# A new beginning for a fused cross-attention and expert kernel: loads on one queue, earlier clears, table and PE warm-up, and the projection bias moved to GpSimd

## Chip, core and metric

The kernel runs on one core of one Trainium2 chip. The metric is the device time of one execution in microseconds (us). Engines are named PE (TensorE), PEld (its weight loads), DVE (VectorE), ACT (ScalarE), POOL (GpSimd) and SP (SyncE, which here only issues DMAs). SPq, ACTq are the DMA issues of SP and ACT.

## What is computed

The input x has 32 blocks of 128 tokens and 256 features. Each block attends over its own context block with 16 heads of 16 features; keys and values are the same context. Then each token goes through one of eight experts, chosen by the largest router logit.

```python
def xattn(x, c, w_proj, b_proj):          # x already layer-normed, c is both keys and values
    scores = einsum('bthd,bshd->bhts', q * s, k * s)
    out = einsum('bhts,bshd->bthd', softmax(scores), v).reshape(B, T, W)
    return out @ w_proj.T + b_proj
x = x + xattn(layernorm(x), ctx, w_proj, b_proj)
...
logits = xf @ Wr.T + br
expert_idx = argmax(logits, axis=-1)
h = relu(einsum('td,efd->etf', xf, W1) + b1[:, None, :])
y = einsum('etf,edf->etd', h, W2) + b2[:, None, :]
x = x + y[expert_idx, arange(tokens)]     # xf is layernorm(x), 256 -> 1024 -> 256
```

## The kernel before, in words

The program is one software pipeline over step numbers -7 to 57. Every engine runs its own list, written by a function `step(s)` that is called for each number; `s.has(lag)` says whether the block `b = s.number - lag` exists, and `s.has_tile(lag)` the same for the 39 expert tiles, which begin at step 16 (`LEAD`). Within a step the order of the calls in the source is the order on the engine, and semaphores tie the engines together. Nothing is reordered by a scheduler.

One attention block passes these stages. SP loads x (`x_sb`, lag -7) and the keys (`k_t`, lag -3). DVE takes the statistics of x (lag -6, L696, L717, L726), POOL the inverse root and the shift (`rs1` L358, `nm1` L339), ACT writes the normed block into `q_pad` (L398, lag -4). PE turns it (four transposes by `turn`, L450, into the PSUM bank called mixed), ACT copies it to `q_t` (L418). PE multiplies queries and keys (`pairings`, L458, 16 heads, into the bank called scores; rows of the trace name the operands in reverse, so `scores<-k_t,q_t` is the first product and `scores<-q_t,k_t` the second). DVE reduces the row maximum (`smax`, L817, 128x2048), PE turns it (L555), DVE adds it into `q_t` (L805), and PE repeats the product in transposed form with the maximum subtracted, the second product. ACT takes the exponential (`p_t`, L408), PE multiplies with the values (L490), ACT copies, PE turns back, DVE normalizes to `o_sb`, PE turns once more, ACT copies to `o_t`, and PE projects: the bias matmul L516 and two L518 matmuls into the bank mixed. DVE adds the block of x once more (`xr_sb`, loaded by SP at lag 1) and writes `row` (L739, lag 2). Layer norm, router and choice of expert follow (lags 2 to 5), and POOL scatters the rows to a DRAM buffer `routed` (L364). The bank scores is one for both products, so the first product of the next block waits for the exponential, and the maximum for that product.

The projection bias reaches the bank mixed through PE: `b_proj_parts` holds b_proj as three bf16 parts in its first three rows (made at the start by eight DVE instructions in `prepare`, L645 to L659), and a bf16 matmul with ones adds their sum. The small constants (`cst`: identity, masks, the lane numbers, the exponent -0.5) come in one load, the five weight and bias loads are issued by ACT, and PE starts only when all of them and `prepare` are done (`consts_in`, `consts_set`).

## Time and profile before

| what | value |
|---|---|
| median of 3 runs | 565.48 us (564.66 to 566.49) |
| the profiled execution | 565.83 us, span of its trace 564.0 us |
| busy share of the span | PE 90%, PEld 79%, DVE 51%, ACT 44%, POOL 23% |
| DMA | 88.54 MB, 157 GB/s on average |
| TensorE granted clock over the span | 0.992 of 2.4 GHz |

The span is what the trace covers; 1.8 us of the execution lie around it. A share is an average over stages. There are three: a start, attention alone up to step 15, and then attention and expert tiles together, with tiles alone at the end.

### The profile page before, as it was taken

How to read it: one execution, taken by the hardware profiler on the slowest of the kernel's cores; microseconds unless marked ns; L12 is line 12 of the kernel's file. 1: busy time of each engine (PE TensorE's matmuls, PEld its weight loads, DVE VectorE, ACT ScalarE, POOL GpSimd, SP SyncE). 2: the span in 40 equal slices, each digit the busy share in tenths (PEclk: the TensorE clock that was granted, in tenths of full speed). 3: DMA queues.
4: the chain of work that ended last, by engine and by line, in shares of the span. 5: the costliest groups of instructions: out<-in, count | busy, mean ns of one | idle time of the engine just before them, and what ended most of it. 6: DMA issues, size and time to landing. Idle time of an engine off the chain costs nothing.

```text
span 564.0 us, 16280 instructions
## 1 busy us (share of the span) xinstructions
PE 505.9 (90%) x5791; PEld 446.9 (79%) x5791; DVE 290.4 (51%) x1392; ACT 250.6 (44%) x576; POOL 130.5 (23%) x245
## 2 busy tenths in 40 slices
PE   1678889988899999999999999998999999999993
PEld 0566777776788888888888888887999999999992
DVE  5557877788755554555544555343444444433210
ACT  2246666666545554544454444533333333333330
POOL 3102333333222222222222222222221111111111
PEclk9999999999999999999999999998999999999998
DMA  4555566659724444444444433333457555555500
GB/s 107 150 177 165 173 191 188 180 195 299 259 91 147 155 152 152 153 152 152 144 142 143 144 123 124 117 124 105 163 181 246 199 181 179 183 182 182 176 1 0
DMA packets 38014, 88.54 MB, mean 157 GB/s; under 512 B 5677, under 2 KB 24624, under 8 KB 32816
## 3 DMA queue, kind: packets, MB, share of 16 engines
q1 hardware_dynamic: 32976, 77.85, 43.1%
q0 software_dynamic: 3408, 8.66, 4.0%
q10 hardware_dynamic: 1552, 1.00, 0.6%
q8 instruction: 48, 0.79, 0.6%
q14 instruction: 30, 0.25, 0.1%
HBM read 77.58 MB, written 10.82 MB: 157 GB/s over the span
## 4 chain that ended last, share of the span: by engine, by line
PE 80%; DVE 9%; ACT 6%; issue 3%; DMA 1%; ACTq 0%; POOL 0%; DVEq 0%; POOLq 0%
PE second L476 25%; PE hidden L466 18%; PE scores L458 13%; PE scores L466 7%; DVE smax L817 7%; PE mixed L518 5%; ACT hid L389 4%; PE mixed L450 3%; PE weighed L490 3%; PE weighed L450 2%; PE mixed L516 1%; DVE row L739 1%; DMA b_sb<-in_b_cols 1%; ACT o_t L428 1%; ACT p_t L408 1%
## 5 line engine op out<-in xcount | busy, mean ns | idle before, releaser
L476 PE MATMUL second<-w_sb,hid 128*128 x624 | 150.1, 384 | 3.0 <-ACT t_nt L434 1.7
L476 PEld LDWEIGHTS second<-w_sb,hid 128*128 128x128 f32 x624 | 113.1, 191 | 20.0 <-issue 7.6
L389 ACT ACTIVATE hid<-hidden,b_now 128x128 f32<-128x128 f32 x220 | 62.9, 369 | 127.8 <-PE hidden L466 124.3
L466 PE MATMUL hidden<-t_nt,w_now 128*128 128x128 f32 x880 | 108.6, 277 | 0.0
L466 PEld LDWEIGHTS hidden<-t_nt,w_now 128*128 128x128 f32 x880 | 104.2, 192 | 2.8
L350 POOL DMA_INDIRECT out<-t_out,t_id x39 | 39.5, 1014 | 188.5 <-DVE t_id L813 188.5
L817 DVE TENSOR_REDUCE smax<-scores 128x16 f32<-128x2048 f32 x32 | 73.3, 2291 | 16.5 <-PE scores L458 16.5
L408 ACT ACTIVATE p_t<-scores 128x2048 f32<-128x2048 f32 x32 | 60.1, 1879 | 38.7 <-PE scores L458 38.7
L739 DVE TENSOR_TENSOR row<-mixed,xr_sb 128x256 f32<-128x256 f32 x32 | 13.6, 425 | 96.5 <-PE mixed L518 96.5
L364 POOL DMA_INDIRECT routed<-row,spot_i x32 | 32.9, 1029 | 85.0 <-DVE spot_i L705 85.0
L458 PEld LDWEIGHTS scores<-q_t,k_t 32*128 32x128 f32 x1024 | 32.8, 190 | 22.5 <-issue 22.5
L458 PE MATMUL scores<-q_t,k_t 32*128 32x128 f32 x1024 | 38.5, 287 | 13.0 <-DVE smax L817 13.0
L389 ACT ACTIVATE hid<-scores,b_now 128x128 f32<-128x128 f32 x92 | 26.3, 368 | 48.6 <-PE scores L466 45.4
L335 POOL TENSOR_TENSOR row<-ve,cst 128x1 f32<-128x1 f32 x32 | 18.2, 569 | 125.4 <-DVE ve L771 125.4
L490 PE MATMUL weighed<-p_t,v_one 128*17 128x128 f32 x1024 | 35.0, 278 | 11.7 <-ACT o_t L428 11.7
L466 PEld LDWEIGHTS scores<-t_nt,w_now 128*128 128x128 f32 x368 | 44.5, 192 | 1.0
L466 PE MATMUL scores<-t_nt,w_now 128*128 128x128 f32 x368 | 44.8, 275 | 0.0
L812 DVE TENSOR_TENSOR t_out<-second,t_res 128x256 f32<-128x256 f32 x39 | 16.4, 420 | 54.8 <-PE second L476 54.5
L458 PE MATMUL scores<-k_t,q_t 32*128 32x128 f32 x1024 | 40.3, 297 | 1.6 <-ACT p_t L408 1.6
L458 PEld LDWEIGHTS scores<-k_t,q_t 32*128 32x128 f32 x1024 | 33.9, 199 | 7.5 <-issue 5.3
L490 PEld LDWEIGHTS weighed<-p_t,v_one 128*17 128x17 f32 x1024 | 26.1, 98 | 16.3 <-issue 15.8
L394 ACT ACTIVATE pv_t<-weighed 128x512 f32<-128x512 f32 x32 | 19.1, 597 | 36.6 <-PE weighed L490 36.6
(109 smaller groups left out, 669.4 us busy)
## 6 DMA issues: line engine op xcount, KB each, us to landing
w_now<-in_w_rows SPq DMA_DIRECT2D x39, 1024.0 KB, 5.4
k_t<-in_ctx_heads SPq DMA_DIRECT2D x32, 256.0 KB, 3.0
w_sb<-in_w_chunks SPq DMA_DIRECT2D x16, 512.0 KB, 5.0
t_in<-routed SPq DMA_DIRECT2D x39, 136.0 KB, 2.1
v_one<-in_ctx_rows SPq DMA_DIRECT2D x32, 136.0 KB
x_sb<-in_x SPq DMA_DIRECT2D x32, 128.0 KB, 2.3
xr_sb<-in_x SPq DMA_DIRECT2D x32, 128.0 KB
b_sb<-in_b SPq DMA_DIRECT2D x1, 1024.0 KB, 8.1
```

What stands on the lines that cost most here:

```text
L350: pool.indirect_dma_start(out=out_rows, out_offset=bass.IndirectOffsetOnAxis(ap=t_id[i % 2][:, 0:1], axis=0), in_=t_out[i % 2][:, :], in_o ...
L364: pool.indirect_dma_start(out=routed, out_offset=bass.IndirectOffsetOnAxis(ap=spot_i[b % 4][:, 0:1], axis=0), in_=row[b % 4][:, :], in_off ...
L389: act.activation(hid[i % 2][:, n, :], src[:, c, :], ACT.Relu, bias=b1_now[i % 2][:, n:n + 1]).then_inc(hid_read, 1)
L408: act.activation(p_t[:, :, :], bank_s[:, :, :], ACT.Exp, scale=SCALE).then_inc(exp_done, 1)
L450: last = pe.transpose(bank[:, first + P * c:first + P * c + P], part, ident)
L458: last = pe.matmul(bank_s[:, PER * j + g, :], left[rows, g, :], right[rows, g, :], start=True, stop=True)
L466: last = pe.matmul(bank[:, c, :], w1_now[i % 3][:, k, f:f + P], t_nt[i % 2][:, k, :], start=(k == 0), stop=(k == KC - 1))
L476: last = pe.matmul(bank_y[:, 0:D], hid[i % 2][:, n, :], w2, start=(n == 0), stop=(n == FC - 1))
L490: last = pe.matmul(bank_v[32 * j:32 * j + DH + 1, P * g:P * g + P], v_one[b % 2][:, h, :], p_t[:, h, :], start=True, stop=True)
L518: last = pe.matmul(bank_m[:, 0:D], o_t[:, c, :], w_proj_sb[:, c, :], start=False, stop=(c == KC - 1))
L739: dve.tensor_tensor(r2[:, 0:D], bank_m[:, 0:D], xr_sb[b2_ % 2][:, :], ALU.add).then_inc(x2_done, 1)
L817: dve.tensor_reduce(smax[:, :, DH:DH + PER], bank_s[:, :, :].rearrange("p (j g) s -> p j g s", j=GROUPS), AX.X, ALU.max).then_inc(row_max, 1)
```

## The change

- SP issues a fixed list of loads first: x of block 0, the first 155 columns of `cst`, x and k of the next blocks alternating, with the five weight and bias loads and the last 128 columns of `cst` (the mask `before`, which only the router needs) between them. ACT issues none of them any more. The keys of blocks 0 to 3 are no longer issued from within the steps.
- DVE clears `q_pad`, `smax` and the bank weighed as its first work, and sets `ones_bf`. What is left of `prepare` (three small copies) moves to step 1. The eight instructions that split b_proj are gone, and with them the matmul L516 of each block.
- POOL adds `b_proj_sb` to `xr_sb` in each step (L389 of the changed kernel), and DVE waits for that (`xr_ready`) where it waited for the load.
- ACT runs an exponential on one column as its first work.
- PE runs 56 matmuls of 128x128 on `ones_bf` into the bank second before anything else, and waits for the weights and masks only ahead of the first projection, in step 2.

```diff
-for _name, _n in (("ident", P), ("before", P), ("taken_first", E), ("given_first", E), ("expert", E),
-                  ("lane", 1), ("power", 1), ("round", 1), ("part0", 1), ("part1", 1), ("part2", 1)):
+for _name, _n in (("ident", P), ("taken_first", E), ("given_first", E), ("expert", E),
+                  ("lane", 1), ("power", 1), ("round", 1), ("before", P)):
...
+            def load_x(b):
+                sp.dma_start(x_sb[b % 4][:, :], x_rows[b * P:b * P + P, :]).then_inc(x_in[b % 4], 16)
+            def load_k(b):
+                sp.dma_start(k_t[b % 4][:, :, :].rearrange("p g s -> p (g s)"),
+                             ctx_heads[b * P:b * P + P, :]).then_inc(k_in[b % 4], 16)
+            load_x(0)
+            sp.dma_start(cst[:, 0:FIRST_CONSTS], consts[:, 0:FIRST_CONSTS]).then_inc(cst_in, 16)
+            load_x(1)
+            load_k(0)
+            load_x(2)
+            load_k(1)
+            load_x(3)
+            sp.dma_start(b_proj_sb[:, :], spread(b_proj, 0, P)).then_inc(consts_in, 16)
+            load_k(2)
+            sp.dma_start(w_proj_sb[:, :, :], w_proj_t.rearrange("(c p) n -> p c n", p=P)).then_inc(consts_in, 16)
+            sp.dma_start(cst[:, FIRST_CONSTS:CONST_WIDTH], consts[:, FIRST_CONSTS:CONST_WIDTH]).then_inc(mask_in, 16)
+            sp.dma_start(wr_sb[:, :, :], wr_t.rearrange("(c p) n -> p c n", p=P)).then_inc(consts_in, 16)
+            sp.dma_start(b_r_sb[:, :], spread(b_r, 0, P)).then_inc(consts_in, 16)
+            sp.dma_start(b1_sb[:, :, :], b1_cols).then_inc(consts_in, 16)
+            load_k(3)
...
-                if s.has(-7):
+                if s.has(-7, 4):
                     b = s.item(-7)
-                    if b >= 4:
-                        sp.wait_ge(norm1, b - 3)
-                    sp.dma_start(x_sb[b % 4][:, :], x_rows[b * P:b * P + P, :]).then_inc(x_in[b % 4], 16)
-                    if b == 0:
-                        sp.dma_start(cst[:, :], consts).then_inc(cst_in, 16)
-                if s.has(-3):
+                    sp.wait_ge(norm1, b - 3)
+                    load_x(b)
+                if s.has(-3, 4):
                     b = s.item(-3)
-                    if b >= 4:
-                        sp.wait_ge(shifted_done, b - 3)
-                    sp.dma_start(k_t[b % 4][:, :, :].rearrange("p g s -> p (g s)"),
-                                 ctx_heads[b * P:b * P + P, :]).then_inc(k_in[b % 4], 16)
+                    sp.wait_ge(shifted_done, b - 3)
+                    load_k(b)
...
+                if s.has(1):
+                    b = s.item(1)
+                    if b == 0:
+                        pool.wait_ge(consts_in, CONSTS_IN)
+                    pool.wait_ge(xr_in[b % 2], 16 * (b // 2 + 1))
+                    pool.tensor_tensor(xr_sb[b % 2][:, :], xr_sb[b % 2][:, :], b_proj_sb[:, :], ALU.add).then_inc(xr_ready, 1)
...
-            act.dma_start(b_proj_sb[:, :], spread(b_proj, 0, P)).then_inc(consts_in, 16)
-            act.dma_start(w_proj_sb[:, :, :], w_proj_t.rearrange("(c p) n -> p c n", p=P)).then_inc(consts_in, 16)
-            act.dma_start(wr_sb[:, :, :], wr_t.rearrange("(c p) n -> p c n", p=P)).then_inc(consts_in, 16)
-            act.dma_start(b_r_sb[:, :], spread(b_r, 0, P)).then_inc(consts_in, 16)
-            act.dma_start(b1_sb[:, :, :], b1_cols).then_inc(consts_in, 16)
+            act.wait_ge(warm_set, 1)
+            act.activation(warm[:, :], warm[:, :], ACT.Exp)
...
+            pe.wait_ge(warm_set, 2)
+            for _ in range(WARM_UP):
+                pe.matmul(bank_y[:, 0:P], ones_bf[:, :], ones_bf[:, :], start=True, stop=True)
             pe.wait_ge(cst_in, 16)
-            pe.wait_ge(consts_in, CONSTS_IN)
             pe.wait_ge(consts_set, CONSTS_SET)
...
+                    if b == 0:
+                        pe.wait_ge(consts_in, CONSTS_IN)
+                        pe.wait_ge(masks_set, MASKS_SET)
                     pe.wait_ge(o_read, b + 1)
                     if s.has(4):
                         pe.wait_ge(logits_read, s.item(4) + 1)
                     else:
                         pe.wait_ge(q_read, s.item(-2) + 1)
-                    pe.matmul(bank_m[:, 0:D], ones_bf[:, :], b_proj_parts[:, :], start=True, stop=False)
                     for c in range(KC):
-                        last = pe.matmul(bank_m[:, 0:D], o_t[:, c, :], w_proj_sb[:, c, :], start=False, stop=(c == KC - 1))
+                        last = pe.matmul(bank_m[:, 0:D], o_t[:, c, :], w_proj_sb[:, c, :], start=(c == 0), stop=(c == KC - 1))
...
+            dve.memset(warm[:, :], 0.0).then_inc(warm_set, 1)
+            dve.memset(ones_bf[:, :], 1.0).then_inc(warm_set, 1)
+            for p in range(2):
+                dve.memset(q_pad[p][:, :, :, DH:ROWS], 0.0).then_inc(consts_set, 1)
+            dve.memset(smax[:, :, :], 0.0).then_inc(consts_set, 1)
+            dve.memset(bank_v[:, :], 0.0).then_inc(consts_set, 1)
             def prepare():
 
-                for p in range(2):
-                    dve.memset(q_pad[p][:, :, :, DH:ROWS], 0.0).then_inc(consts_set, 1)
-                dve.memset(smax[:, :, :], 0.0).then_inc(consts_set, 1)
-                dve.memset(bank_v[:, :], 0.0).then_inc(consts_set, 1)
-                dve.memset(ones_bf[:, :], 1.0).then_inc(consts_set, 1)
+                dve.wait_ge(mask_in, 16)
                 dve.wait_ge(cst_in, 16)
-                dve.tensor_copy(before[:, :], const("before")).then_inc(consts_set, 1)
-                dve.tensor_copy(taken[:, :], const("taken_first")).then_inc(consts_set, 1)
+                dve.tensor_copy(before[:, :], const("before")).then_inc(masks_set, 1)
+                dve.tensor_copy(taken[:, :], const("taken_first")).then_inc(masks_set, 1)
                 dve.tensor_copy(given[:, :], const("given_first")).then_inc(pick, 1)
                 dve.wait_ge(consts_in, CONSTS_IN)
...
-                split, rest, kept = sem("split"), o_sb[:, :, :].rearrange("p h d -> p (h d)"), xr_sb[1][:, :]
-                dve.tensor_copy(b_proj_parts[:, :], b_proj_sb[:, :]).then_inc(split, 1)
-                dve.wait_ge(split, 1)
-                dve.tensor_tensor(rest, b_proj_sb[:, :], b_proj_parts[:, :], ALU.subtract).then_inc(split, 1)
-                dve.tensor_scalar(kept, b_proj_parts[:, :], const("part0"), None, ALU.mult).then_inc(split, 1)
-                dve.wait_ge(split, 3)
-                dve.tensor_copy(b_proj_parts[:, :], rest).then_inc(split, 1)
-                dve.wait_ge(split, 4)
-                dve.scalar_tensor_tensor(out=kept, in0=b_proj_parts[:, :], scalar=const("part1"), in1=kept,
-                                         op0=ALU.mult, op1=ALU.add).then_inc(split, 1)
-                dve.tensor_tensor(rest, rest, b_proj_parts[:, :], ALU.subtract).then_inc(split, 1)
-                dve.wait_ge(split, 6)
-                dve.scalar_tensor_tensor(out=kept, in0=rest, scalar=const("part2"), in1=kept,
-                                         op0=ALU.mult, op1=ALU.add).then_inc(split, 1)
-                dve.wait_ge(split, 7)
-                dve.tensor_copy(b_proj_parts[:, :], kept).then_inc(consts_set, 1)
-
             def step(s):
-                if s.number == -5:
+                if s.number == 1:
...
-                    dve.wait_ge(xr_in[b2_ % 2], 16 * (b2_ // 2 + 1))
+                    dve.wait_ge(xr_ready, b2_ + 1)
```

On ACT, the very beginning of the program, before:

```order
L377 DMA b_proj_sb<-in_b_proj 128x256
L378 DMA w_proj_sb<-in_w_proj_t 128x2x256
L379 DMA wr_sb<-in_wr_t 128x2x8
L380 DMA b_r_sb<-in_b_r 128x8
L381 DMA b_sb<-in_b_cols 128x64
L398 ACT_TABLE_LOAD
L398 ACTIVATE q_pad<-x_sb,nm,rs 128x4x4x16 x2
```

and the same place of the changed kernel:

```order
L409 ACT_TABLE_LOAD
L409 ACTIVATE warm<-warm 128x1
L426 ACTIVATE q_pad<-x_sb,nm,rs 128x4x4x16 x2
L446 ACTIVATE q_t<-mixed 128x512
L426 ACTIVATE q_pad<-x_sb,nm,rs 128x4x4x16
```

The table load stands ahead of the first `q_pad` in both, but no longer behind that instruction's wait for POOL.

On DVE, from its first instruction to the statistics of block 1, before:

```order
L696 BN_STATS st<-x_sb 128x6
L717 BN_AGGR mv<-st 128x2
L726 TENSOR_SCALAR ve<-mv 128x1
L634 MEMSET q_pad 128x16x16 x2
L635 MEMSET smax 128x128
...
L645 CAST b_proj_parts<-b_proj_sb 128x256
...
L659 CAST b_proj_parts<-xr_sb 128x256
L696 BN_STATS st<-x_sb 128x6
```

and now:

```order
L663 MEMSET warm 128x1
L664 MEMSET ones_bf 128x128
L666 MEMSET q_pad 128x16x16 x2
L667 MEMSET smax 128x128
L668 MEMSET weighed 128x512
L714 BN_STATS st<-x_sb 128x6
L735 BN_AGGR mv<-st 128x2
L744 TENSOR_SCALAR ve<-mv 128x1
L714 BN_STATS st<-x_sb 128x6
```

The statistics of block 1 stand right behind those of block 0.

On PE, the projection of block 0 in step 2, before:

```order
L458 MATMUL scores<-q_t,k_t 128x128 x16
L516 MATMUL mixed<-b_proj_parts,ones_bf 128x256
L518 MATMUL mixed<-w_proj_sb,o_t 128x256 x2
L450 MATMUL weighed<-cst,pv_t 128x128 x4
L450 MATMUL mixed<-cst,q_pad 128x128 x4
```

and now:

```order
L488 MATMUL scores<-q_t,k_t 128x128 x16
L550 MATMUL mixed<-w_proj_sb,o_t 128x256 x2
L480 MATMUL weighed<-cst,pv_t 128x128 x4
L480 MATMUL mixed<-cst,q_pad 128x128 x4
L587 MATMUL hidden<-cst,smax 128x128
```

One row is gone in each block and the rest keeps its order.

## Rows read from the trace of the kernel before

**Rows 1.** The page, part 4: the chain that ended last, shares of the span by engine.

```profile
PE 80%; DVE 9%; ACT 6%; issue 3%; DMA 1%; ACTq 0%; POOL 0%; DVEq 0%; POOLq 0%
```

**Rows 2.** The chain in order of time, 0 to 60 us: start, us, what.

```profile
2.71 4.99 DMA b_sb<-in_b_cols
...
10.68 0.43 DVE st L696
...
14.86 2.07 PE scores L458 x32
16.95 2.30 DVE smax L817
...
28.38 2.14 PE scores L458 x32
...
32.98 1.21 PE scores L458 x32
```

**Rows 3.** The timeline, 0 to 30 us: start, us, engine, line, [idle before <-releaser].

```profile
5.06 0.43 DVE L696 BATCH_NORM_STATS2 st<-x_sb 128x6 f32<-128x256 f32 x1 [5.06 <-DMA x_sb<-in_x]
...
6.83 0.65 POOL L358 TENSOR_TENSOR rs<-ve,cst 128x1 f32<-128x1 f32 x1
...
7.93 1.28 ACT L398 ACT_TABLE_LOAD   x1 [7.93 <-POOL nm L339]
...
9.23 0.60 ACT L398 ACTIVATE q_pad<-x_sb,nm,rs 128x256 f32<-128x256 f32 x1
...
11.02 1.08 PE L450 MATMUL mixed<-cst,q_pad 128*128 128x128 f32 x4 [11.02 <-DVE b_proj_parts L659]
...
12.52 0.55 POOL L358 TENSOR_TENSOR rs<-ve,cst 128x1 f32<-128x1 f32 x1
...
13.46 0.55 POOL L358 TENSOR_TENSOR rs<-ve,cst 128x1 f32<-128x1 f32 x1
...
13.77 1.09 PE L450 MATMUL mixed<-cst,q_pad 128*128 128x128 f32 x4 [1.67 <-ACT q_t L418]
```

**Rows 4.** The timeline, 62 to 92 us: attention alone, parts of two steps.

```profile
64.62 0.33 SPq L299 DMA_DIRECT2D xr_sb<-in_x  x1
...
66.73 0.54 POOL L358 TENSOR_TENSOR rs<-ve,cst 128x1 f32<-128x1 f32 x1
...
70.40 0.28 PE L516 MATMUL mixed<-b_proj_parts,ones_bf 128*128 128x256 bf16 x1
...
70.52 1.03 PE L518 MATMUL mixed<-w_proj_sb,o_t 128*128 128x256 f32 x4
...
70.59 1.06 POOL L364 DMA_INDIRECT routed<-row,spot_i  x1 [3.33 <-DVE spot_i L705]
...
72.16 0.63 PE L450 MATMUL mixed<-cst,q_pad 128*128 128x128 f32 x4 [0.17 <-DVE row L739]
...
72.97 0.57 POOL L335 TENSOR_TENSOR row<-ve,cst 128x1 f32<-128x1 f32 x1 [1.31 <-DVE ve L771]
...
74.15 0.54 POOL L358 TENSOR_TENSOR rs<-ve,cst 128x1 f32<-128x1 f32 x1
```

**Rows 5.** Window in the shared stage: length, busy PE, PEld, DVE, ACT, POOL, granted clock, DMA.

```profile
200.00:230.00 30.00, 28.03 (x340) 24.43 (x340) 16.05 (x80) 14.57 (x34) 7.78 (x14) 1.00 0.47 148
```

**Rows 6.** DMA issues, 0 to 8 us: tile, queue, count, KB each, us to landing.

```profile
cst<-in_consts SPq DMA_DIRECT2D x1, 143.0 KB, 4.7
```

**Rows 7.** Landing of the loads of x issued in 0 to 20 us.

```profile
DMA to landing us min/median/max: 2.0/3.5/5.0
```

**Rows 8.** All matmuls of line L516: ns min/median/max, first and last start.

```profile
L516 PE MATMUL mixed<-b_proj_parts,ones_bf x32: 272/283/417, 40.9 to 390.0; 128*128 128x256 bf16 x32
```

**Rows 9.** PE's timeline around 386 us.

```profile
385.06 0.42 PE L450 MATMUL second<-cst,t_n 128*128 128x128 f32 x2
387.15 3.04 PE L476 MATMUL second<-w_sb,hid 128*128 x8 [1.67 <-ACT t_nt L434]
```

**Rows 10.** Window behind that gap, columns as in group 5.

```profile
388.00:390.00 2.00, 2.00 (x7) 1.34 (x6) 0.00 (x0) 0.00 (x0) 0.00 (x0) 0.50 0.93 367
```

More of the change, by code:

```diff
@@ L149, in build @@
         b_proj_sb = sb("b_proj_sb", [P, D], F32)
-        b_proj_parts = sb("b_proj_parts", [P, D], BF16)
         w_proj_sb = sb("w_proj_sb", [P, KC, D], F32)
@@ L203, in build @@
         tile_expert = sb("tile_expert", [P, TILES], I32)
+        warm = sb("warm", [P, 1], F32)
         w1_now = [sb(f"w1_now{i}", [P, KC, F], F32) for i in range(3)]
@@ L214, in build @@
         t_out = [sb(f"t_out{i}", [P, D], F32) for i in range(2)]
-        cst_in, consts_in, consts_set = sem("cst_in"), sem("consts_in"), sem("consts_set")
+        cst_in, mask_in, consts_in = sem("cst_in"), sem("mask_in"), sem("consts_in")
+        consts_set, masks_set, pad_set, warm_set = sem("consts_set"), sem("masks_set"), sem("pad_set"), sem("warm_set")
         b2_in, w2_in, spare_written = sem("b2_in"), sem("w2_in"), sem("spare_written")
@@ L243, in build @@
         CONSTS_IN = 16 * 5
-        CONSTS_SET = 9
+        CONSTS_SET = 4
+        MASKS_SET = 2
+        FIRST_CONSTS = CONST_WIDTH - P
+        WARM_UP = 56
         NUMBERS = 9
@@ L325, in _ @@
             pool.wait_ge(number_set, 5)
-            pool.memset(pad[:, D:D + 1], NOWHERE).then_inc(consts_set, 1)
+            pool.memset(pad[:, D:D + 1], NOWHERE).then_inc(pad_set, 1)
             for p in range(4):
@@ L839, in constants @@
     put("round", 4 * P)
-    for part in range(3):
-        put(f"part{part}", (lane == part)[:, None])
     return t
```

3 lines of the change are left out of this document (2 added, 1 removed).

## The prediction

> **What bounds the kernel now.** I read the chain of work that ended last first, then its pieces in order of time at the start, then the timeline of all engines there, then one step of each later stage. The chain is 80% PE, 9% DVE, 6% ACT [rows 1]. It has almost no DMA in it, and no stage waits for an absolute time: what the start loses, every later step carries to the end, and what it gains as well. So two things can change the time: when the first blocks get through, and what a step costs.
>
> At the start the chain runs through the last of the loads that ACT issues (`b_sb`, landed at 7.70), the split of the bias on DVE that waits for it, the statistics of block 1 at 10.68, which stand behind that split, and on to the first product at 14.86 and the first `smax` at 16.95 [rows 2]. Beside it the timeline shows that block 0 was ready much earlier: x had landed at 5.06, POOL took the root at 6.83, ACT spent 1.28 us on its table at 7.93 while it was waited for, `q_pad` was done at 9.83, and PE turned it at 11.02 only because `b_proj_parts` was the last thing it waited for [rows 3].
>
> In the attention stage a step takes 7.42 us (POOL's root L358 at 66.73 and again at 74.15; the chain is first product, `smax`, second product, projection, L739, the transposes, first product). L516 starts at 70.40 and L518 at 70.52; then DVE's L739 is what the transposes at 72.16 waited for [rows 4]. In the shared stage PE is busy 28.03 of 30 us [rows 5]: there PE bounds by itself.
>
> **The start, part by part.** First the arrival of `cst`, which POOL needs. It was issued at 1.18 and took 4.7 us [rows 6], so 5.88; POOL's root began 0.95 later, at 6.83, behind the small writes into `row` [rows 3]. Now 155 of 286 columns come, with nothing of ACT's queue between them. No row shows this load. The bounds are no gain (5.88) and the best landing of an early load of x, 2.0 us [rows 7], which gives 3.2. I take 3.6 us to landing, near the median of 3.5 [rows 7]: 4.8, a gain of 1.1. The statistics of block 0 have to keep up, so x must land by 4.7 where it landed at 5.06; with 3.5 us behind its issue at 0.74 it lands at 4.2.
>
> POOL's root then starts at 5.75 and the normed block on ACT 1.10 later, at 6.85 (7.93 less 6.83 [rows 3]), without the table: it was loaded in the first microseconds, and the whole trace shows one load for Identity, Copy, Exp and Relu, so an exponential brings in all. The table would have made it 1.30 later. Done after 0.60, turned from 7.55. The warm-up may still be running: L516 keeps the next matmul waiting 0.12 us for 256 columns at 2.4 GHz [rows 4], so 56 matmuls of 128 columns are 3.4 us at that clock and 6.7 at 1.2 GHz; begun at about 1.1 they end between 4.5 and 7.8. That costs 0.2 us at worst.
>
> Block 1 follows one POOL round later, 0.94 us (12.52 to 13.46 [rows 3]): `q_pad` at 7.79. ACT copies `q_t` of block 0 behind it and behind the transposes, which end at 8.63 at 1.2 GHz: from 8.7 to 9.28. PE turns block 1 from 9.42, 0.14 behind that copy as before. Before this was 13.77 [rows 3]; so 4.35 us are gained, and with the intervals behind it unchanged (first product 1.09 later, `smax` another 2.09) the first `smax` starts at 12.6 instead of 16.95 [rows 2]. 3.25 of these need no faster landing. The keys of block 0 are the fourth load, issued at about 2.1; even at the worst 5.0 us [rows 7] they land at 7.1, ahead of 10.5.
>
> The initial clears (some 1.5 us of DVE) now lie in its wait for x, idle until 5.06 [rows 3]; without that cover they would cost their 1.5 us. The three copies left of `prepare` sit in step 1, where DVE waits for PE's transposes; uncovered they would cost 0.3. The fifteen loads on SP end at about 7.6 (0.45 each); the next one waits for `norm1` of block 0, at 7.45, so it is delayed by nothing to speak of.
>
> **The clock.** The granted clock reads 1.00 from the first row on, but the durations do not agree: four transposes took 1.08 and 1.09 us at the start [rows 3] and 0.63 later [rows 4], a product 2.07 and 2.14 us until 28.38 and 1.21 at 32.98 [rows 2]. So PE ran at 1.2 GHz up to about 30 us, and the record starts later than that. Were it at 2.4 GHz throughout, turn 0 would give 0.45, turn 1 0.5, and the first product 0.9; behind the first `smax` three more products are 0.93 shorter each: 4.7 us in all. But the raised clock must survive gaps. At 385.48 PE had done small matmuls, sat idle for 1.67 us, and ran eight large ones from 387.15 in 3.04 us [rows 9], with a granted clock of 0.50 from 388 on [rows 10]. Here PE would idle about 1.7 us between the two turns' ends and the product's start, then over 2 us in each `smax` of 2.30. I take it that the clock falls in them, and that the warm-up pays for turn 0 and half of turn 1: 0.6 us; bounds 0 and 4.7.
>
> The Trainium skill (TensorE: Matmul & The Clock Gate, "Why this matters for your kernels") says that gaps of PE have to be longer than any of these to bring the clock down. By that rule the time would be that of the first rival below. The trace disagrees: 1.67 us went before the fall at 388.
>
> **The bias.** L516 ran 32 times, from 40.9 to 390.0 us, 0.28 us each [rows 8], but overlapped: L518 starts 0.12 behind it [rows 4]. That is what PE gets back, in attention alone because L518, L739 and the transposes follow one another, and in the shared stage because PE is the bound. 32 x 0.12 = 3.8 us. The bounds are half of it, if waits of the shared stage take their part back, and 32 x 0.21, if the whole step between products had to be counted: 1.9 and 6.7.
>
> POOL pays with one add of 128x256 with two inputs. No row shows it; POOL's adds of one column take 0.57 us [rows 4] and DVE's statistics of the same 128x256 take 0.43 [rows 3], so below lies about 0.6, above perhaps 2; I take 0.8. The block of x is issued at 64.62, lands by 69.6 at the slowest [rows 4, 7], and the add stands between the root at 66.73 (done 67.27) and the scatter at 70.59, before which POOL sat idle for 3.33 us [rows 4]. DVE wants the result one and a half steps later. So it costs nothing; if the cover were gone it would cost up to 0.8 us a step. Behind it wait the scatter and, in the next round, L335 with 1.31 us of slack [rows 4].
>
> **Sum.** 4.35 + 0.6 + 3.8 = 8.8 us off the profiled execution of 565.83: 557.0. The median of the runs is 0.35 lower than that execution, well inside what the clock's luck makes of it, and I leave 557.0.
>
> **Rivals.**
> - The clock stays up through the start (chance 0.22). For it: PE is fed in bursts and nothing in the first 30 us of the trace shows a fall. Against it: the fall behind 386 us [rows 9, 10]. Instead of 0.6 the clock gives 4.7: 552.9.
> - The time moves by the start alone, with late landings (0.12): `cst` at 5.88 as before, the clock's 0.6 lost behind the warm-up's own end, L516 worth 1.9. 3.25 + 1.9 = 5.2: 560.7. For it speaks that the first list asks for k of four blocks, 256 KB each, on top of x and the constants.
> - The change does not do what it says (0.02): the loads are in effect the bound, block 1 is held until about 13, and only L516 counts; 562 to 565.
> - Slower (0.04): POOL becomes late. From the point where its add ends after 71.9 (the scatter's 70.59 plus the slack of 1.31), an add of 4.6 us, L335 and L339 slip, ACT's normed block with them, and PE waits for it in its order. Each microsecond beyond costs 32 in all; at 5 us the 0.4 beyond are 13, so 565.8 - 8.8 + 13 = 570. An add that long is eight times POOL's one-column add, and only that speaks against it.
> - The forecast: 0.60.
>
> **How the numbers follow.** The range takes in the forecast with its bounds and most of both neighbours: 552.8 to 560.8. A measurement of this kernel tells about 0.3%, 1.7 us, from no change. Faster by more than that is all but the slow case and part of the last but one: 0.94; same 0.02; slower 0.04.
>
> **What would show it.** In the new profile the table load stands at about 1 us on ACT; 56 matmuls stand on PE from 1.1 us; the first transposes of `q_pad` start near 7.6, the first `smax` near 12.6, or near 11 and the next products at 1.2 us each if the clock held. From 40 us on a step is 7.30 us instead of 7.42. POOL's adds show under 1 us and its idle time before the scatter some 2.5 instead of 3.33. I am wrong if the first `smax` is not 3 to 6 us earlier, if the steps keep their 7.42, or if DVE's L739 waits for POOL.

## The result, and the profile after

| what | before | after |
|---|---|---|
| median of the runs | 565.18 us (563.81 to 566.49, 20 runs) | 561.54 us (559.62 to 565.37, 20 runs) |
| the profiled execution | 565.83 us, span 564.0 us | 562.2 us, span 560.4 us |
| granted clock over the span | 0.992 | 0.979 |

The ratio is 0.9937 [0.9926, 0.9948]: the change is worth 3.6 us. The prediction had 8.8 us and a range of 552.8 to 560.8; the measured time lies 0.7 us above it. The chain by engine answers to [rows 1] and tells nothing of this:

```profile
PE 79%; DVE 9%; ACT 5%; issue 3%; SPq 1%; DMA 1%; POOL 0%; DVEq 0%; POOLq 0%; ACTq 0%
```

The timeline of the changed kernel, 0 to 16 us (start, us, engine, line, [idle before <-releaser]), answers to [rows 3]:

```profile
0.74 1.28 ACT L409 ACT_TABLE_LOAD   x1 [0.74 <-PEq L891]
...
1.09 4.82 PE L473 MATMUL second<-ones_bf 128*128 128x128 bf16 x56 [1.09 <-DVE ones_bf L664]
...
2.76 0.43 DVE L714 BATCH_NORM_STATS2 st<-x_sb 128x6 f32<-128x256 f32 x1 [0.44 <-DMA x_sb<-in_x]
...
3.58 0.10 POOL L351 MEMSET pad<- 128x1 f32 x1 [2.35 <-DMA cst<-in_consts]
...
5.50 0.60 ACT L426 ACTIVATE q_pad<-x_sb,nm,rs 128x256 f32<-128x256 f32 x1 [3.26 <-POOL nm L364]
...
6.24 0.63 PE L480 MATMUL mixed<-cst,q_pad 128*128 128x128 f32 x4 [0.33 <-ACT q_pad L426]
...
8.21 1.17 PE L488 MATMUL scores<-k_t,q_t 32*128 32x128 f32 x32
...
8.34 2.95 SPq L269 DMA_DIRECT2D x_sb<-in_x  x4
...
12.53 0.43 DVE L714 BATCH_NORM_STATS2 st<-x_sb 128x6 f32<-128x256 f32 x1 [3.23 <-DMA x_sb<-in_x]
...
13.28 2.28 DVE L835 TENSOR_REDUCE smax<-scores 128x16 f32<-128x2048 f32 x1
...
15.62 0.48 PE L587 MATMUL hidden<-cst,smax 128*128 128x128 f32 x1 [5.65 <-DVE smax L835]
```

The beginning went better than forecast. x of block 0 landed 2.0 us after its issue, `cst` 2.3 us after, and the first product stood at 8.21 where the prediction's intervals had put it at 10.5 (12.6 less 2.09). But it ended at 9.4, and the first `smax` started at 13.28. In DVE's list it stands behind the statistics of block 4, whose x was issued as the sixteenth load, at 8.34. The chain in order of time, 0 to 40 us, answers to [rows 2]:

```profile
8.34 4.17 DMA x_sb<-in_x
12.53 0.44 DVE st L714
...
13.37 2.21 DVE smax L835
...
16.09 2.07 PE scores L488 x32
...
20.62 2.12 PE scores L488 x32
...
24.70 2.14 PE scores L488 x32
...
29.29 1.21 PE scores L488 x32
```

Ahead of this piece the chain holds nothing but SP's issues. From here the pattern is that of [rows 2], 3.7 us earlier, with three products at 2.1 us each behind the first `smax`. The windows of the changed kernel (length, busy PE, PEld, DVE, ACT, POOL, granted clock, DMA, as in [rows 5]) show why they are slow:

```profile
12.00:14.00 2.00, 0.00 (x0) 0.00 (x0) 1.40 (x4) 0.00 (x0) 0.55 (x1) 1.00 0.96 272
14.00:16.00 2.00, 0.38 (x1) 0.18 (x1) 1.97 (x3) 0.60 (x1) 0.27 (x1) 0.64 0.38 150
16.00:18.00 2.00, 2.00 (x33) 1.80 (x32) 0.86 (x3) 0.00 (x0) 0.82 (x2) 0.50 0.22 72
...
28.00:30.00 2.00, 1.19 (x36) 0.89 (x32) 1.94 (x6) 1.08 (x2) 0.00 (x0) 0.95 0.09 31
```

PE did nothing from 9.97, where its third turn ended, to 15.62. Within that the granted clock fell to 0.50, that is 1.2 GHz, and it stayed there till 28. So the 56 warm-up matmuls had raised the clock (turns of 0.63 us, a product of 1.17), and the wait for a load gave it back. The Trainium skill (TensorE: Matmul & The Clock Gate, "Why this matters for your kernels") warns that an idle gap of PE between bursts of matmuls brings the clock down; this one, of 5.65 us, agrees with it.

A step of attention alone, timeline 62 to 84 us, answers to [rows 4]:

```profile
65.21 0.73 POOL L389 TENSOR_TENSOR xr_sb<-xr_sb,b_proj_sb 128x256 f32<-128x256 f32 x1 [1.71 <-DMA xr_sb<-in_x]
...
66.64 1.13 PE L550 MATMUL mixed<-w_proj_sb,o_t 128*128 128x256 f32 x4
...
66.83 1.06 POOL L395 DMA_INDIRECT routed<-row,spot_i  x1 [0.89 <-DVE spot_i L723]
...
68.37 0.63 PE L480 MATMUL mixed<-cst,q_pad 128*128 128x128 f32 x4 [0.17 <-DVE row L757]
```

The projection starts at 66.64 and the transposes at 68.37, 1.73 us later. Before it was 70.52 to 72.16, 1.64 us, and 1.76 us from L516 on [rows 4]. L516 is gone, and the pair of L518 takes 1.13 instead of 1.03 us. A step takes 7.40 to 7.41 us instead of 7.42.

### Where the time went, by blocks

The table gives the start of `smax` of a block, or of `t_out` of the last tiles (the sum of expert and input on DVE), less that of the kernel before: what had been gained by then in one profiled execution of each. The kernel before had 16.95, 30.54, 96.56, 126.26, 152.37, 344.76 and 541.92 us there.

| kernel | block 0 | 2 | 11 | 15 | 18 | 31 | tile 36 |
|---|---|---|---|---|---|---|---|
| after | -3.67 | -3.68 | -3.85 | -3.93 | -4.00 | -4.07 | -3.72 |
| e1_smax_first | -7.23 | -8.30 | -8.15 | -8.23 | -7.99 | -8.29 | -8.60 |
| e2_x4_early | -5.30 | -5.49 | -4.43 | -4.51 | -3.73 | -3.90 | -4.28 |
| e3_bias_back | -4.48 | -4.50 | -4.48 | -4.21 | -4.05 | -4.04 | -5.83 |
| e4_no_warm | -4.18 | -5.10 | -5.26 | -5.34 | -3.94 | -4.26 | -6.40 |
| e5_first_no_warm | -5.94 | -5.94 | -6.09 | -6.16 | -3.90 | -4.26 | -6.41 |
| e7_first_no_table | -6.62 | -7.68 | -7.54 | -7.62 | -7.40 | -7.38 | -7.66 |
| e8_first_act_queue | -3.86 | -4.92 | -4.54 | -4.61 | -4.65 | -4.77 | -4.93 |
| e9_first_fillers | -6.88 | -8.31 | -8.46 | -8.54 | -8.10 | -8.47 | -8.79 |
| e10_bias_alone | -1.77 | -1.77 | -1.01 | -1.09 | +0.98 | +0.67 | -1.49 |
| e12_fillers_lag2 | -6.83 | -9.73 | -9.89 | -9.97 | -8.34 | -8.42 | -8.83 |
| e13_fillers_lag2_x4 | -7.38 | -10.28 | -10.44 | -10.52 | -10.59 | -10.96 | -11.38 |
| e15_lag2 | -3.39 | -3.39 | -2.33 | -2.41 | -2.48 | -2.78 | -3.09 |

Of the 3.7 us, all but some tenths were there at block 0. A single execution carries up to 2 us of its own luck, at blocks 16 to 18 and at 388 us, so totals are compared by medians and steps by pieces of this table.

### The profile page after: what moved, and what is told of

Same layout as the page of the kernel before. It is cut to its first block, busy times and chain, and to the rows that moved or that the text cites. A ratio compares the mean times of both kernels' runs of the same rounds, so it can differ in the third digit from the quotient of the medians.

```text
span 560.4 us, 16357 instructions
## 1 busy us (share of the span) xinstructions
PE 507.7 (91%) x5815; PEld 449.2 (80%) x5815; DVE 288.8 (52%) x1385; ACT 251.0 (45%) x577; POOL 154.0 (27%) x277
## 4 chain that ended last, share of the span: by engine, by line
PE 79%; DVE 9%; ACT 5%; issue 3%; SPq 1%; DMA 1%; POOL 0%; DVEq 0%; POOLq 0%; ACTq 0%
PE second L506 25%; PE hidden L496 18%; PE scores L488 13%; PE scores L496 7%; DVE smax L835 7%; PE mixed L550 6%; ACT hid L417 4%; PE weighed L520 3%; PE mixed L480 3%; PE weighed L480 2%; DVE row L757 1%; ACT o_t L456 1%; DMA x_sb<-in_x 1%; ACT p_t L436 1%; PE second L480 0%
## 5 line engine op out<-in xcount | busy, mean ns | idle before, releaser
L389 POOL TENSOR_TENSOR xr_sb<-xr_sb,b_proj_sb 128x256 f32<-128x256 f32 x32 | 23.3, 728 | 95.8 <-DMA xr_sb<-in_x 95.8
L395 POOL DMA_INDIRECT routed<-row,spot_i x32 | 33.1, 1034 | 18.6 <-DVE spot_i L723 14.1
```

What stands on the lines that cost most here:

```text
L389: pool.tensor_tensor(xr_sb[b % 2][:, :], xr_sb[b % 2][:, :], b_proj_sb[:, :], ALU.add).then_inc(xr_ready, 1)
L395: pool.indirect_dma_start(out=routed, out_offset=bass.IndirectOffsetOnAxis(ap=spot_i[b % 4][:, 0:1], axis=0), in_=row[b % 4][:, :], in_off ...
```

## The experiments

The edits are to the changed kernel, except e10. "Beside" is the kernel before in the same comparison: 564.69 us (21 runs) for e1 to e4, 565.83 us (23) for e5, e8, e9 and e10, 564.65 us (11) for e7, e12, e13 and e15. One and the same kernel thus has medians up to 1.2 us apart. Where kernels of different comparisons are set against each other, no difference of about that size can be told.

| kernel | median us (range, runs) | ratio to before |
|---|---|---|
| after | 561.54 (559.62 to 565.37, 20) | 0.9937 [0.9926, 0.9948] |
| e1_smax_first | 558.43 (557.3 to 559.5, 6) | 0.9884 [0.9861, 0.9906] |
| e2_x4_early | 559.67 (559.11 to 561.63, 6) | 0.9900 [0.9879, 0.9921] |
| e3_bias_back | 561.65 (559.54 to 567.42, 12) | 0.9950 [0.9924, 0.9975] |
| e4_no_warm | 561.66 (559.5 to 563.76, 10) | 0.9945 [0.9925, 0.9965] |
| e5_first_no_warm | 559.49 (557.01 to 561.02, 6) | 0.9891 [0.9869, 0.9914] |
| e8_first_act_queue | 562.13 (559.42 to 566.53, 12) | 0.9943 [0.9919, 0.9967] |
| e9_first_fillers | 555.56 (553.88 to 558.41, 6) | 0.9825 [0.9795, 0.9855] |
| e10_bias_alone | 564.92 (562.97 to 565.64, 12) | 0.9985 [0.9972, 0.9998] |
| e7_first_no_table | 558.14 (557.84 to 559.48, 6) | 0.9886 [0.9866, 0.9905] |
| e12_fillers_lag2 | 556.82 (553.56 to 558.59, 6) | 0.985 [0.982, 0.988] |
| e13_fillers_lag2_x4 | 554.17 (553.04 to 555.84, 6) | 0.9813 [0.9791, 0.9836] |
| e15_lag2 | 561.26 (560.18 to 562.81, 6) | 0.9936 [0.9914, 0.9958] |

**e1: the row maximum ahead of the statistics.** In steps -2 and -1 the three statistics instructions of blocks 4 and 5 stand behind `smax` instead of ahead of it.

```diff
+                late = s.number in (-2, -1)
-                if nw:
+                if nw and not late:
                     dve.wait_ge(x_in[bw % 4], 16 * (bw // 4 + 1))
...
                                       AX.X, ALU.max).then_inc(row_max, 1)
+                if nw and late:
+                    dve.wait_ge(x_in[bw % 4], 16 * (bw // 4 + 1))
...
```

> The changed kernel, with the statistics of blocks 4 and 5 on DVE behind the row maxima of blocks 0 and 1 (steps -2 and -1) instead of ahead of them. Theory A (the start's gain went into DVE's order: smax of block 0 stands behind the statistics of block 4, whose x lands at 12.5 us): the first smax starts at about 9.5 us instead of 13.3 and the time falls by 3.8 us against the changed kernel, by 5 to 7 if PE's clock then stays at 2.4 GHz. Theory B (the start is limited by the bytes of the first loads, so that something else waits as long): the first smax comes early, but a later instruction waits for block 4 or 5, and the time falls by less than 1.5 us.

Its timeline, 8 to 18 us:

```profile
8.48 1.17 PE L488 MATMUL scores<-k_t,q_t 32*128 32x128 f32 x32
...
9.72 2.29 DVE L836 TENSOR_REDUCE smax<-scores 128x16 f32<-128x2048 f32 x1
...
12.17 0.43 DVE L842 BATCH_NORM_STATS2 st<-x_sb 128x6 f32<-128x256 f32 x1 [0.16 <-DMA x_sb<-in_x]
12.32 1.17 PE L488 MATMUL scores<-k_t,q_t 32*128 32x128 f32 x32
...
16.00 2.09 PE L488 MATMUL scores<-q_t,k_t 32*128 32x128 f32 x32 [2.50 <-DVE smax L836]
```

and a window of it:

```profile
14.00:16.00 2.00, 0.00 (x0) 0.03 (x1) 2.00 (x2) 0.60 (x1) 0.00 (x0) 0.53 0.77 281
```

`smax` starts 0.07 us behind its product, 3.6 us earlier than before the edit, and the statistics of block 4 wait only 0.16 us for their load. The second product still runs at 2.4 GHz; PE's granted clock falls at 14.1 us, and the next two products take 2.09. In the profile the whole lead is 8.3 us from block 2 on; by medians, each against the kernel before beside it, it is 6.3 us against the change's 3.6. The first `smax` came where it was expected. The time fell by 2.6 us against the changed kernel (3.1 by the two medians themselves), less than the 3.8 expected, though far more than the other theory allows, and the clock did not stay up.

**e2: the load earlier instead.** x of block 4 is issued ahead of the last five loads, as soon as its buffer is free.

```diff
+            sp.wait_ge(norm1, 1)
+            load_x(4)
             sp.dma_start(cst[:, FIRST_CONSTS:CONST_WIDTH], consts[:, FIRST_CONSTS:CONST_WIDTH]).then_inc(mask_in, 16)
...
-                if s.has(-7, 4):
+                if s.has(-7, 5):
```

> The changed kernel, with the load of x of block 4 issued on SP as soon as its buffer is free (about 6.15 us), ahead of the last five of the fifteen loads, instead of at 8.34. Theory A1 (it was late by its place in the list): it lands near 9.7, the first smax starts near 10.5, and the time falls by about 2.8 us. Theory B (it was late by the backlog of bytes ahead of it on the DMA engines): it still lands after 11.5, and the time falls by 1.2 us at most.

The issue moved from 8.34 to 5.78, and the landing, seen at the statistics that waited for it, from 12.53 to 10.90:

```profile
5.78 0.34 SPq L269 DMA_DIRECT2D x_sb<-in_x  x1
...
10.90 0.43 DVE L716 BATCH_NORM_STATS2 st<-x_sb 128x6 f32<-128x256 f32 x1 [2.79 <-DMA x_sb<-in_x]
```

So 2.56 us of earlier issue bought 1.63: the load took 5.1 us instead of 4.2, and the result lies between the two theories. Other kernels that keep the changed kernel's order (e3, e4, e15) show how far such a pair of executions can be trusted. There the same load was issued at 7.90, 7.89 and 8.99, landed 3.8 to 4.1 us later, and the first `smax` started at 12.47, 12.77 and 13.56. Against these e2 gains 0.8 to 1.9 us at the first `smax`, and 5.1 us stays the longest. Both the place in the list and the loads ahead of it held the load back. The first `smax` came at 11.65 instead of 13.28, and by medians the gain over the kernel before is 5.0 us instead of 3.6.

**e3: the bias matmul back.** A bf16 matmul of the old shape on zeros stands in the place of L516; POOL's add stays. DVE clears one tile more at the start for it.

```diff
+                    pe.matmul(bank_m[:, 0:D], ones_bf[:, :], nothing[:, :], start=True, stop=False)
                     for c in range(KC):
-                        last = pe.matmul(bank_m[:, 0:D], o_t[:, c, :], w_proj_sb[:, c, :], start=(c == 0), stop=(c == KC - 1))
+                        last = pe.matmul(bank_m[:, 0:D], o_t[:, c, :], w_proj_sb[:, c, :], start=False, stop=(c == KC - 1))
...
+            dve.memset(nothing[:, :], 0.0).then_inc(consts_set, 1)
```

> The changed kernel, with the bf16 matmul of 128x256 put back ahead of each projection, on zeros (the bias still comes from POOL). Theory C (the matmul hid a weight load of the projection, so that its removal was worth 0.02 us a step): the time rises by 0.3 to 0.8 us, and a step of attention alone takes 7.42 us again. The step of the prediction (0.12 us each): it rises by 3.8 us.

The lead stays at 4.50 to 4.48 from block 2 to block 11 (0.25 us are lost at once behind that), where that of the changed kernel grows from 3.68 to 3.85: 0.02 us a step is what the matmul costs. The ratios' intervals overlap nearly whole. Why it costs so little is in the rows of the weight loads. First the kernel before, its PEld at 70 us, then the changed kernel's at the same place:

```profile
70.40 0.10 PEld L516 LDWEIGHTS mixed<-b_proj_parts,ones_bf 128*128 128x128 bf16 x1
70.41 0.74 PEld L518 LDWEIGHTS mixed<-w_proj_sb,o_t 128*128 128x128 f32 x4
```

```profile
66.63 0.73 PEld L550 LDWEIGHTS mixed<-w_proj_sb,o_t 128*128 128x128 f32 x4
```

Before, the first fp32 weights were loaded from 70.41, while L516 ran from 70.40; the first matmul of the projection came 0.12 behind L516. Now the load begins at 66.63, and no earlier matmul lies beside it. The matmul was the cover of a weight load that must happen anyway. With the matmul back in e3, the pair starts 0.12 behind it again and takes 1.03 us again (65.92 and 66.04). The shared stage shows the same on PE. Before:

```profile
204.83 0.28 PE L516 MATMUL mixed<-b_proj_parts,ones_bf 128*128 128x256 bf16 x1
204.95 1.03 PE L518 MATMUL mixed<-w_proj_sb,o_t 128*128 128x256 f32 x4
205.81 0.60 PE L450 MATMUL weighed<-cst,pv_t 128*128 128x128 f32 x4
```

and the changed kernel:

```profile
200.88 1.13 PE L550 MATMUL mixed<-w_proj_sb,o_t 128*128 128x256 f32 x4
201.85 0.60 PE L480 MATMUL weighed<-cst,pv_t 128*128 128x128 f32 x4
```

From the first matmul of the projection to the next work it was 0.98 us and is 0.97. From block 18 to block 31 the lead grows by 0.07 us in all; in the other kernels without the matmul it changes by -0.02 to 0.37 us over the same blocks, where 13 times 0.12 would be 1.6. The Trainium skill (TensorE: Matmul & The Clock Gate, "Step-by-step: what each phase is for") states the mechanism: PE pulls a weight load ahead of the matmuls in flight. By it the removal was worth less than the row of L516 says, and these rows agree.

**e4: no warm-up.** `WARM_UP = 56` becomes `WARM_UP = 0`.

> The changed kernel without the 56 matmuls at the start. Theory A (the first smax waits for the load of block 4 whatever PE does): transposes and first product at 1.2 GHz end near 11.8 us, before 13.3, and the time stays within 0.5 us. Rival (the warm-up is worth its 1.5 us of shorter first matmuls, or more through the moment at which the clock rises): the time rises by 1.5 us or more.

Its timeline, 8 to 13 us:

```profile
8.81 2.09 PE L488 MATMUL scores<-k_t,q_t 32*128 32x128 f32 x32
...
12.02 0.43 DVE L714 BATCH_NORM_STATS2 st<-x_sb 128x6 f32<-128x256 f32 x1 [3.43 <-DMA x_sb<-in_x]
```

The first product starts at 8.81 and takes 2.09 us, so it ends 1.5 us later than with the warm-up; the first `smax` starts at 12.77, still behind the statistics of block 4 (12.02, idle 3.43 for the load). The median is 561.66: the 56 matmuls are worth nothing that the runs can tell in the changed kernel, because what they gain lies inside that wait.

**e5: e1 without the warm-up.** The same line in e1.

> Row maxima first, as in the first experiment, and without the 56 matmuls. Theory D (the warm-up is worth something once no load stands ahead of the first smax: the first two turns, two products and one more at 2.4 GHz instead of 1.2, some 3 us): the first smax starts near 12 us instead of 9.7 and the time is 2 to 3.5 us above the kernel with row maxima first. Rival (the clock rises earlier by itself and gives it back): less than 1 us above.

Here the product is what `smax` waits for: 11.01 instead of 9.72, and block 2 is 2.36 us later than in e1. In the profile the warm-up is worth that much once the wait is gone. The medians do not confirm it: e1 lies 6.26 us under the kernel before beside it, e5 6.34; the two medians themselves, from different comparisons, are 1.1 us apart. The profile of e5 also had no fall of the clock at 388 us and so ended at -6.41; what the warm-up gains in one place, such luck can hide, and six runs of each leave its worth open.

**e8: the five loads on ACT's queue again, on top of e1.** The first of the five is shown.

```diff
-            sp.dma_start(b_proj_sb[:, :], spread(b_proj, 0, P)).then_inc(consts_in, 16)
+            act.dma_start(b_proj_sb[:, :], spread(b_proj, 0, P)).then_inc(consts_in, 16)
...
             act.wait_ge(warm_set, 1)
```

> Row maxima first, and the five weight and bias loads issued by ACT ahead of its table load, as in the kernel before, everything else in place. Theory E (one queue pays by the order of arrival: on two queues x and the first constants share the DMA engines with the weights): POOL's first root starts later than 4.5 us by 0.5 to 1.5, the first smax at 10.2 to 11.2 instead of 9.7, the time 0.5 to 1.5 us up. Rival (the order of arrival is worth nothing, and SP's shorter list brings x of block 4 sooner): same time or up to 1 us less.

Its timeline, 0 to 14 us:

```profile
5.40 0.43 DVE L715 BATCH_NORM_STATS2 st<-x_sb 128x6 f32<-128x256 f32 x1 [3.08 <-DMA x_sb<-in_x]
...
6.03 0.10 POOL L346 MEMSET pad<- 128x1 f32 x1 [4.80 <-DMA cst<-in_consts]
...
10.93 2.09 PE L488 MATMUL scores<-k_t,q_t 32*128 32x128 f32 x32
...
13.09 2.29 DVE L836 TENSOR_REDUCE smax<-scores 128x16 f32<-128x2048 f32 x1 [2.31 <-PE scores L488]
```

x of block 0 lands at 5.40 against 2.85 in e1, `cst` at 6.03 against 3.18: the landings of the kernel before (5.06 [rows 3], 5.88 [rows 6]) are back. The lead at block 2 is 3.4 us smaller than e1's; by medians the gain is 3.7 us instead of 6.3, and each ratio lies outside the other's interval. That is more than the 0.5 to 1.5 us expected: 0.9 of the 3.4 us is the first product, which ran at 1.2 GHz here (2.09 us against 1.17): the granted clock reads 1.00 up to 10 us and 0.50 from 11 us on. So with the row maxima first, keeping the five loads away from the first ones is worth 2.6 of the 6.3 us. In the changed kernel's own order, where `smax` waits for block 4, it was not measured. Whether the second queue does the harm or only their early issue, this run doesn't separate.

**e9: e1 and matmuls in the gaps.** 30 matmuls on `ones_bf` follow the first two products, 16 come ahead of the product of step 0.

```diff
                     if s.has(0):
+                        if s.number == 0:
+                            for _ in range(16):
+                                pe.matmul(bank_y[:, 0:P], ones_bf[:, :], ones_bf[:, :], start=True, stop=True)
...
                     pairings(q_t[b % 4], k_t[b % 4]).then_inc(scores_done, 1)
+                    if s.number in (-2, -1):
+                        for _ in range(30):
+                            pe.matmul(bank_y[:, 0:P], ones_bf[:, :], ones_bf[:, :], start=True, stop=True)
```

> Row maxima first, and additional matmuls on ones into the bank second where PE waits for DVE or ACT at the start: 30 behind the first product of blocks 0 and 1 and 16 ahead of that of block 2. They change no result. Theory F (PE's clock falls at about 14 us because of the gaps, and three or four products behind it cost 0.9 us each more): the granted clock stays at 1.00 from its first rise on, the third smax starts near 19.4 instead of 22.2, and the time falls by 2 to 3 us against the kernel with row maxima first. Rival (the gaps are not what brings it down): the same time or slightly more.

Its timeline, 9 to 22 us, and a window of it:

```profile
14.06 0.43 DVE L848 BATCH_NORM_STATS2 st<-x_sb 128x6 f32<-128x256 f32 x1 [1.71 <-DMA x_sb<-in_x]
...
15.41 2.28 DVE L842 TENSOR_REDUCE smax<-scores 128x16 f32<-128x2048 f32 x1
...
17.83 1.17 PE L488 MATMUL scores<-q_t,k_t 32*128 32x128 f32 x32 [2.21 <-DVE smax L842]
```

```profile
16.00:18.00 2.00, 0.17 (x4) 0.20 (x8) 2.00 (x2) 0.52 (x1) 0.00 (x0) 1.00 0.22 45
```

The clock held through the start, with a gap of 2.21 us in it, and every product took 1.17. But the load of block 4 landed at 14.06 here, and its statistics stand ahead of the second `smax`: the lead at block 2 is e1's. The third `smax` was expected at 19.4 and stands at 22.23. The median, 555.56, is 10.3 us under the kernel before beside it, where e1's was 6.3; the two medians themselves are 2.9 us apart. The profile, with the same lead for both at block 2, doesn't account for this gain: it is one execution of each, and e1's was the best of its six. In this execution the next thing that is late is the load.

**e10: the bias alone.** The kernel before with the bias on POOL (its add is that of the change): the split and L516 are gone, the loads and the rest stay as they were.

```diff
-                    pe.matmul(bank_m[:, 0:D], ones_bf[:, :], b_proj_parts[:, :], start=True, stop=False)
...
-                    dve.wait_ge(xr_in[b2_ % 2], 16 * (b2_ // 2 + 1))
+                    dve.wait_ge(xr_ready, b2_ + 1)
```

> The kernel before with the bias on POOL alone: no split on DVE, no matmul L516, POOL adds it to x; loads, clears, table and PE's start as before. The start part of it (no split ahead of the statistics of block 1): the first smax 2 to 3 us earlier than 16.95. The rest by theory C: steps 0.02 us shorter, in all 2.5 to 3.5 us below the kernel before. By the prediction's 0.12 a step: 6 to 7 us below.

Without the split the start is 1.77 us earlier; 0.9 of that are gone by block 3, since the clock rose later, and from there to block 15 the lead grows by 0.02 us a block, as in the changed kernel. The median is 564.92 against 565.83, a ratio of 0.9985 [0.9972, 0.9998]: 0.9 us. That is less than expected on both counts, 2 to 3 us at the first `smax` and 2.5 to 3.5 in all, and far from the 6 to 7 us that 0.12 a step would give.

**e15: POOL's add one step later.** In the changed kernel POOL waits for the load of `xr_sb`, and the scatter stands behind that.

```diff
-                if s.has(1):
-                    b = s.item(1)
+                if s.has(2):
+                    b = s.item(2)
```

> The changed kernel with POOL's add of the bias one step later (lag 2 instead of 1), where its x has long landed, ahead of DVE's use in the same step. Theory G (from block 14 on POOL waits up to 5 us for the load of x that it adds to, and the scatter and the roots behind it in its order become late): POOL no longer waits for that load, its idle time ahead of the scatter is back, the steps of the turn from attention alone to attention with tiles are shorter, and the time falls by 0.5 to 2 us. Rival (POOL's lateness is covered everywhere): same time within 0.5 us, or up to 1 us more where DVE now waits for the add.

POOL's waits between 100 and 160 us (engine, what, releaser: us in total, times, longest), of the changed kernel and then of e15:

```profile
POOL xr_sb L389 <- DMA xr_sb<-in_x: 20.7, 7, 5.3
```

```profile
POOL routed L395 <- DVE spot_i L723: 22.4, 7, 5.9
```

The wait for the load is gone and POOL idles as long at the scatter; the ratio is that of the changed kernel (0.9936 and 0.9937). POOL's waits cost nothing that the runs can tell.

**e7: e1 without the early exponential.**

```diff
-            act.wait_ge(warm_set, 1)
-            act.activation(warm[:, :], warm[:, :], ACT.Exp)
```

> Row maxima first, without ACT's early exponential, so that the table is loaded at the first block on ACT (about 5.3 us). By the prediction's term the first turn of PE comes 1.3 us later, and with it the first smax (near 11.0 instead of 9.7 to 10.1) and the time. Rival (the landing of the next x or PE's warm-up takes up a part): less than 0.7 us.

The first `smax` starts at 10.33 against 9.72, and the lead at block 2 is 7.68 against 8.30. The medians, 558.14 and 558.43, show no difference; 0.6 us is below what they tell. `q_pad` came at 6.38 instead of 5.09; half of these 1.3 us reached the row maximum. So the whole 1.3 that the prediction gave to the table was too much in this order, and the first `smax` was not at 11.0, as expected by that term.

**e12: e9 with the later add.** 

> Row maxima first, the additional matmuls at the start, and POOL's add one step later. Both theories F and G: below the kernel with additional matmuls by 0.3 to 2 us, near 554.5. If G is wrong: the same as that kernel, about 10 us below the kernel before.

Here the load of block 4 did not hold the second `smax` (13.97), and the lead reached 9.73 at block 2. At block 18 1.6 us of what block 15 had were lost, though POOL no longer waits for a load. The median is 556.82, not the 554.5 expected, and e9's within the intervals: here too the later add brings nothing.

**e13: all of it, with the load of block 4 early.** 

> As the kernel before it in this list, and x of block 4 loaded as soon as its buffer is free. With additional matmuls the second smax started at 15.4 only because the load of block 4 had landed at 14.0. If that is the next thing: the second smax near 13.7, the third about 1.5 us earlier than without, and 1 to 2 us off the time. Rival (another load of the first 10 us, k of block 3 or x of block 5, takes its place): less than 0.5 us.

The lead is 10.28 us at block 2 and 11.38 at the end. The median is 554.17, 0.9813 [0.9791, 0.9836] of the kernel before: the lowest of all, 10.5 us under the kernel before where the changed kernel has 3.6. Its interval overlaps those of e9 and e12, so its lead over them isn't shown. Nor is it shown that the early load brought it: in e12 that load held nothing up any more, and block 2 comes only 0.55 us earlier than there.

## Why the prediction failed, step by step

- **The start, 4.35 us: it gave 3.67, by another way.** Three of its steps erred to the safe side. `cst` had landed by 3.58 (4.8 was taken), the turn came at 6.24 (7.55), the first product at 8.21 (10.5). Then "with the intervals behind it unchanged (first product 1.09 later, `smax` another 2.09)" failed. This interval was not fixed: DVE's list has the statistics of a later block ahead of `smax`, and they were early enough only while everything else was late. The prediction followed the new list of loads for x, `cst` and k of the first blocks, and dismissed the next one with "it is delayed by nothing to speak of". That is the step: nobody asked who stands behind that load. It was issued 0.74 us later than foreseen (8.34 for 7.6) and took 4.17 us, but the late issue matters less: in e3 and e4 it was issued at 7.9, and its statistics still started at 11.72 and 12.02. e1 takes away this wait alone and gains 3.6 us at block 0; e2 takes off 1.6 us of it from the other side.
- **The clock, 0.6 us: nothing.** That it falls in the gaps was right: in e1, without the long wait, it fell at 14.1 us. The warm-up made both turns and the first product fast, 1.8 us in all by the rows at either level, but this lay inside the wait for the load (e4). What cost was behind it: with the order mended and the gaps filled, the clock holds (e9). The rival with a raised clock was given 0.22 and 552.9 us; what comes nearest to it is e13 with 554.17, which needs the new order, the matmuls in the gaps and two edits more.
- **The bias, 3.8 us: 0.4.** L516 was priced by the 0.12 us between its start and that of L518. This is the time until the next matmul starts, not what goes when L516 goes. The term of 32 x 0.12 measured 0.02 a block in attention alone and 0.07 us in all of the 13 blocks from 18 to 31. e3 and e10 show it from either side. The 0.21 of the upper bound stands in no row, and even the lower bound, 1.9, was too high, because the prediction doubted the waits of the shared stage and not the weight load.
- **POOL: right.** The add took 0.73 us (0.8 was taken), DVE never waited for it, and e15 shows that POOL's new wait costs nothing. The idle before the scatter went to 0.89 us and not to 2.5, because the add waits for its load: 1.71 us there, 0.73 for the add and 0.89 make up the old 3.33.
- **The signs to look for.** The table load at 0.74, the 56 matmuls from 1.09 and the add under 1 us came as said. "The steps keep their 7.42" was named as what would prove it wrong, and they all but did.
- **The rivals.** None had this mechanism. The third (562 to 565, chance 0.02) came nearest in time and in kind: a load was the bound, but that of block 4, ahead of the first row maximum, and not one that holds block 1; and it kept L516 at its full price. The start alone with late landings (560.7) rests on a wrong reason: the landings were early.

By size the bias is the term that failed most. Of the 5.1 us that the sum of 8.8 has too much, it is 3.4, the start 0.7 and the clock 0.6; the rest is lost in the tiles. With the bias alone put right the sum would have given 560.5, just inside the range, so the start and the clock carried the time across its end.

The pieces of the profile sum to what was measured: 3.67 at block 0, 0.4 from the steps up to block 31, 0.3 more in the tiles up to 411 us, and 0.64 lost again in a late tile at 440 us; 3.72 remain.

Two things stay open. In the profiles of e4, e5, e10 and e12 1.4 to 2.3 us are lost between blocks 15 and 18; in e12 POOL waits for no load, so that wait isn't needed for it; the granted clock reads 1.00 in all four from 118 to 154 us, so it isn't a fall of the clock; and no run isolated the cause. And the worth of the warm-up in e1 differs between the profile (2.4 us) and the medians (none to 1.1).

## What to carry to other kernels

When a start is made faster, look in each engine's list for what stands ahead of the instruction that you want early, and follow the load behind it too: the next load in the list is part of the path as soon as the first ones are not. The start of one matmul less that of another is not the price of the first; ask which weight load it covers. And look for the waits behind a warm-up: here one of 5.65 us took the clock back before the work was dense, and the warm-up paid nothing.

## What the runs showed of the hardware

- **The first loads land twice as late with five others issued beside them by ACT.** With ACT's five loads (the kernel before, e8) x of block 0 took 4.3 to 4.7 us to land and `cst` 4.7 to 4.8; with SP's list alone (the changed kernel, e1) they took 2.0 to 2.1 and 1.9 to 2.3. The kernel before loads `cst` whole, 143 KB; the other three load 77.5 KB first, so for `cst` e8 against e1 is the clean pair.
- **The clock's fall is not decided by the gap alone.** At the same place two kernels show the same wait, and different clocks behind it. First e3, then the changed kernel, on PE:

```profile
383.01 1.99 PE L507 MATMUL second<-w_sb,hid 128*128 x8 [1.69 <-ACT t_nt L463]
```

```profile
382.90 3.52 PE L506 MATMUL second<-w_sb,hid 128*128 x8 [1.67 <-ACT t_nt L462]
```

The same eight matmuls took 1.99 us behind a wait of 1.69, and 3.52 behind one of 1.67. That is 1.5 us, and e3, e4, e5 and e10, none of which had the fall, gain 1.8 to 2.2 us between block 31 and the last tiles of the table; it is one reason for the spread of the runs. In e1 the clock fell at 14.1, when PE had been idle for 0.6 us, with gaps of 1.83 us and less before that. In e9 it held through a gap of 2.21 us. The section of the Trainium skill cited above speaks of longer gaps than these and does not cover such falls.

- **A two-input instruction of DVE on 8 elements took five times as long beside POOL's add.** In e5:

```profile
125.11 0.74 POOL L389 TENSOR_TENSOR xr_sb<-xr_sb,b_proj_sb 128x256 f32<-128x256 f32 x1 [4.44 <-DMA xr_sb<-in_x]
125.15 0.71 DVE L761 CUSTOM_DVE_ANT_0 given_x<-chosen,given 1x8 f32<-1x8 f32 x1
```

Its median over 39 is 0.15 us. The same happened once more in e5 (0.70), twice in e4 (0.61, 0.65) and once in e2 (0.43), each time from a start within the add to the add's end; in no kernel was this instruction over 0.2 us outside an add. The Trainium skill (GPSIMD Engine Reference, "Key points") says that POOL shares its SBUF interfaces with VectorE and contends with instructions that have two inputs; the rows agree, for this instruction with its two inputs.
